# One layer of early-fusion attention on one core: the engines' orders rewritten, with the second normalisation turned one iteration later, the output product added in two parts, and the scores mostly in one batch

### What is the reference?

```python
h = einsum('bnf,of->bno', patches(x), W) + b + pos_emb        # 128 images, 16 tokens of 256
h = concatenate([h, txt], axis=1)                             # 48 tokens each
# attention: 16 heads of dimension 16 over 48 tokens, causal mask
qkv = layernorm(h) @ W_qkv + b_qkv
attn = softmax(q @ k.T * scale + mask)
h = h + (attn @ v) @ W_out + b_out
# ffn: weights rounded to -1, 0, 1; one largest value over the whole tensor
xn = layernorm(layernorm(h)) * ln_gamma + ln_beta
gamma = max(abs(xn)); beta = mean(abs(weight))
h = h + einsum('bsd,du->bsu', clip(xn * 128 / gamma), w_q) * (gamma * beta / 128)
```

### Which lines change?

All of the loops over t are written out as one list of calls for each engine, in a new order. In it:

- the turn of the second normalisation of group s - 1 (pe_turn_norm, act_norm2) stands at the start of iteration s + 1, and no longer at the end of iteration s;
- the output product is computed in two parts (rows 0 and 1 in one bank, row 2) with two residual additions, where it was three and three;
- scores 0 of an iteration come in one call for all 8 slots; the others are still two calls of four slots, which now stand side by side but for units 2 and 7;
- pe_norm and act_norm1 are one call for each half of the columns;
- VectorE writes z1 at the head of its iteration and z2 near its end.

```diff
         def pe_iteration(pe, s, par, prev, cur, nxt, emb):
...
+            if emb:
+                pe_embed(pe, s + 2, par, 0)
+            if s >= 2:
+                pe_turn_norm(pe, s - 2, 0)
+            if prev:
+                pe_values(pe, s - 1, 1 - par, 6)
+            if cur:
+                pe_scores(pe, s, par, 0, None, prev)
+            if prev:
+                pe_turn(pe, s - 1, 1 - par, 7)
+            if emb:
+                pe_embed(pe, s + 2, par, 1)
+            if nxt:
+                pe_norm(pe, s + 1, 1 - par, 0, emb)
+            if cur:
+                pe_scores(pe, s, par, 1, 0, prev)
+                pe_scores(pe, s, par, 1, 1, prev)
+            if nxt:
+                pe_norm(pe, s + 1, 1 - par, 1, emb)
+            if prev:
+                pe_values(pe, s - 1, 1 - par, 7)
+            if cur:
+                pe_scores(pe, s, par, 2, 0, prev)
+            if s >= 2:
+                pe_turn_norm(pe, s - 2, 1)
+            if cur:
+                pe_turn(pe, s, par, 0)
+                pe_scores(pe, s, par, 2, 1, prev)
+            if nxt:
+                pe_project(pe, s + 1, 1 - par, 0, 0)
+                pe_project(pe, s + 1, 1 - par, 0, 1)
+            if cur:
+                pe_values(pe, s, par, 0)
+                pe_scores(pe, s, par, 3, 0, prev)
+                pe_scores(pe, s, par, 3, 1, prev)
+            if nxt:
+                pe_project(pe, s + 1, 1 - par, 1, 0)
+            if cur:
+                pe_turn(pe, s, par, 1)
...
+            if prev:
+                pe_turn_outputs(pe, s - 1, 0)
+            if nxt:
+                pe_project(pe, s + 1, 1 - par, 1, 1)
+            if prev:
+                pe_turn_outputs(pe, s - 1, 1)
+            if cur:
+                pe_scores(pe, s, par, 4, 0, prev)
+                pe_scores(pe, s, par, 4, 1, prev)
+                pe_values(pe, s, par, 1)
+                pe_turn(pe, s, par, 2)
+            if prev:
+                pe_project_out(pe, s - 1, 0)
+            if nxt:
+                pe_project(pe, s + 1, 1 - par, 2, 0)
+            if cur:
+                pe_turn(pe, s, par, 3)
+            if prev:
+                pe_project_out(pe, s - 1, 1)
+            if cur:
+                pe_values(pe, s, par, 2)
+                pe_scores(pe, s, par, 5, 0, prev)
+                pe_scores(pe, s, par, 5, 1, prev)
+                pe_values(pe, s, par, 3)
+            if nxt:
+                pe_project(pe, s + 1, 1 - par, 2, 1)
...
-        def pe_project_out(pe, s, r):
-            if r == 0:
+        def pe_project_out(pe, s, part):
+            if part == 0:
                 pe.wait_ge(c_ev, after(s, 2, 2))
...
             elif not last(s):
-                pe.wait_ge(w_ev, after(s, 3, r))
-            for k in range(KT):
-                mm = nc.tensor.matmul(C_bank(s, 2 + r)[:, 0:E], saT[:, k, r * P:(r + 1) * P], wo_sb[:, k, :],
-                                      start=(k == 0), stop=(k == KT - 1))
+                pe.wait_ge(w_ev, after(s, 2, 1))
+            for r in (0, 1) if part == 0 else (2,):
+                for k in range(KT):
+                    mm = nc.tensor.matmul(C_bank(s, 2 + part)[:, (r % 2) * E:(r % 2 + 1) * E],
+                                          saT[:, k, r * P:(r + 1) * P], wo_sb[:, k, :],
+                                          start=(k == 0), stop=(k == KT - 1))
             mm.then_inc(w_mm, 1)
```

More of the change, by code:

```diff
@@ new lines, in pe_iteration, with pe_head @@
+            if cur:
+                pe_scores(pe, s, par, 7, 0, prev)
+                pe_turn(pe, s, par, 5)
+            if nxt:
+                pe_turn_values(pe, s + 1, 1 - par, 1)
+            if s == 0:
+                pe_columns(pe, "mean")
+            if cur:
+                pe_scores(pe, s, par, 7, 1, prev)
+                pe_values(pe, s, par, 4)
+                pe_values(pe, s, par, 5)
+                pe_turn(pe, s, par, 6)
+        def pe_head(pe):
+            pe_embed(pe, 1, 1, 0)
+            pe_embed(pe, 1, 1, 1)
+            pe.wait_ge(wq_max, 2)
+            pe_rows(pe, "weights")
+            pe_columns(pe, "weights")
+            pe_norm(pe, 0, 0, 0, True)
+            pe_norm(pe, 0, 0, 1, True)
+            pe_project(pe, 0, 0, 0, 0)
+            pe_project(pe, 0, 0, 0, 1)
+            pe_project(pe, 0, 0, 1, 0)
+            pe_project(pe, 0, 0, 1, 1)
+            pe_project(pe, 0, 0, 2, 0)
+            pe_project(pe, 0, 0, 2, 1)
+            pe_turn_values(pe, 0, 0, 0)
+            pe_turn_values(pe, 0, 0, 1)
@@ L271, in pe_scores, with pe_end @@
+        def pe_end(pe):
+            pe_turn_norm(pe, ST - 1, 0)
+            pe_turn_norm(pe, ST - 1, 1)
         def pe_scores(pe, s, par, t, part, prev):
             c, hh = t % 4, t // 4
-            if part == 0:
+            if part != 1:
                 if t == 0:
@@ L278, in pe_scores @@
                     pe.wait_ge(s_ev, after(s, 8, t - 1))
-            for slot in range(4 * part, 4 * part + 4):
+            for slot in range(SLOTS) if part is None else range(4 * part, 4 * part + 4):
                 for v in range(2):
@@ L286, in pe_scores @@
                                               start=(low == 0), stop=(low == 1))
-            if part == 1:
+            if part != 0:
                 mm.then_inc(s_mm, 1)
@@ L355, in pe_embed, with pe_norm @@
                 mm.then_inc(e_mm, 1)
-        def pe_norm(pe, s, par, emb):
-            pe.wait_ge(zz1, after(s, 3, 3))
-            for k in range(KT):
[L361 to L365, removed]
+        def pe_norm(pe, s, par, k, emb):
+            if k == 0:
+                pe.wait_ge(zz1, after(s, 3, 3))
+            A_free(pe, s, 1 + k, emb)
+            for r in range(R):
+                mm = nc.tensor.transpose(A_bank(par, 1 + k)[:, r * P:(r + 1) * P], z1[:, r, k * P:(k + 1) * P],
+                                         ident[:])
+            mm.then_inc(h_mm, 1)
         def pe_project(pe, s, par, r, ch):
@@ L428, in pe_turn_norm @@
             for r in range(R):
-                mm = nc.tensor.transpose(C_bank(s, 5 + k)[:, r * P:(r + 1) * P], z2[:, r, k * P:(k + 1) * P], ident[:])
+                mm = nc.tensor.transpose(C_bank(s, 4 + k)[:, r * P:(r + 1) * P], z2[:, r, k * P:(k + 1) * P], ident[:])
             mm.then_inc(t_mm, 1)
         def act_iteration(act, s, par, prev, cur, nxt, emb):
[L434 to L470, removed]
@@ new lines, in act_iteration @@
+            if prev:
+                act_turned(act, s - 1, 1 - par, 7)
+            if s >= 2:
+                act_norm2(act, s - 2, 0)
+            if nxt:
+                act_norm1(act, s + 1, 1 - par, 0)
+            if cur:
+                act_exp(act, s, 0)
+            if nxt:
+                act_norm1(act, s + 1, 1 - par, 1)
+            if prev:
+                act_half(act, s - 1, 1 - par, 7)
+            if cur:
+                act_exp(act, s, 1)
+            if s >= 2:
+                act_norm2(act, s - 2, 1)
@@ new lines, in act_iteration @@
+            if cur:
+                act_turned(act, s, par, 0)
+                act_turned(act, s, par, 1)
+            if prev:
+                act_outputs(act, s - 1, 0)
+            if nxt:
+                act_high(act, s + 1, 0)
+            if cur:
+                act_exp(act, s, 2)
+            if prev:
+                act_outputs(act, s - 1, 1)
+            if cur:
+                act_exp(act, s, 3)
+                act_turned(act, s, par, 2)
+                act_turned(act, s, par, 3)
+                act_exp(act, s, 4)
@@ new lines, in act_iteration @@
+            if nxt:
+                act_high(act, s + 1, 1)
+            if cur:
+                act_half(act, s, par, 3)
+                act_turned(act, s, par, 4)
+                act_exp(act, s, 5)
+            if nxt:
+                act_values(act, s + 1, 1 - par, 0)
+                act_high(act, s + 1, 2)
+            if cur:
+                act_turned(act, s, par, 5)
+                act_exp(act, s, 6)
+            if nxt:
+                act_values(act, s + 1, 1 - par, 1)
+            if cur:
+                act_turned(act, s, par, 6)
+                act_exp(act, s, 7)
@@ L472, in act_high, with act_head, act_end @@
+        def act_head(act):
+            act_norm1(act, 0, 0, 0)
+            act_norm1(act, 0, 0, 1)
+            act_high(act, 0, 0)
+            act_high(act, 0, 1)
+            act_high(act, 0, 2)
+            act_values(act, 0, 0, 0)
+            act_values(act, 0, 0, 1)
+        def act_end(act):
+            act_norm2(act, ST - 1, 0)
+            act_norm2(act, ST - 1, 1)
         def act_high(act, s, r):
@@ L484, in act_high, with act_norm1, act_turned, act_exp @@
                                  rows[:, :, D:2 * D].unsqueeze(2).to_broadcast([P, J, 2, D]), ACT.Copy).then_inc(qk_hi, 1)
-        def act_norm1(act, s, par):
-            if not (s == 0):
+        def act_norm1(act, s, par, k):
+            if k == 0 and not (s == 0):
```

(166 more changed lines are left out.)

182 lines of the change are left out of this document (45 added, 137 removed).

### Where does the old version spend its time?

How to read it: one execution, slowest core, us unless ns; L and a number is a source line. 1 busy time by engine, 2 the same in 40 slices (tenths; PEclk the granted TensorE clock), 3 DMA queues, 4 the chain that set the end, 5 groups by cost and what they waited for, 6 DMA issues and landing times.

```text
span 679.7 us, 23853 instructions
## 1 busy us (share of the span) xinstructions
PE 585.8 (86%) x10406; PEld 436.8 (64%) x10406; DVE 526.4 (77%) x984; ACT 318.0 (47%) x653; POOL 276.9 (41%) x313
## 2 busy tenths in 40 slices
PE   4479889899998989899899898998989899786497
PEld 3246667676666666667667676766676666665376
DVE  4666778887879796988787888879787978652697
ACT  0234636464555454545546374556564545532121
POOL 0145454545445362635263545444453635320000
PEclk9679999999899999999898999899989979876699
DMA  7301010101010101010100001010000000000044
GB/s 235 89 1 49 11 40 9 43 3 49 2 49 2 49 3 48 3 49 3 48 2 20 32 7 45 2 49 2 25 4 10 2 3 3 3 2 1 0 185 186
DMA packets 11848, 23.29 MB, mean 34 GB/s; under 512 B 2144, under 2 KB 5856, under 8 KB 11744
## 3 DMA queue, kind: packets, MB, share of 16 engines
q1 hardware_dynamic: 11744, 21.77, 9.7%
HBM read 13.37 MB, written 6.29 MB: 29 GB/s over the span
## 4 chain that ended last, share of the span: by engine, by line
PE 41%; DVE 35%; issue 11%; POOL 7%; ACT 3%; DMA 1%; SPq 1%; DVEq 0%; POOLq 0%; ACTq 0%
PE psA L377 6%; PE psA L352 6%; PE psO L312 6%; DVE Sm L590 5%; PE psS L283 5%; DVE qT L709 4%; PE psPC L296 4%; DVE O L618 4%; DVE z L662 4%; DVE kT L709 4%; DVE qkv L699 3%; POOL kp L563 3%; DVE mx L594 3%; PE psPC L417 3%; DVE st L714 3%
## 5 line engine op out<-in xcount | busy, mean ns | idle before, releaser
L538 POOL TENSOR_TENSOR Pr<-Sm,mx 128x384 f32<-128x384 f32 x128 | 109.7, 857 | 259.5 <-DVE mx L594 258.7
L453 ACT ACTIVATE PT<-psPC 128x384 f32<-128x384 f32 x128 | 64.4, 503 | 187.4 <-PE psPC L296 187.0
L590 DVE SCALAR_TENSOR_TENSOR Sm<-psS,small,mask 128x384 f32<-128x384 f32 x128 | 76.3, 596 | 83.2 <-PE psS L283 83.2
L377 PE MATMUL psA<-wq,hT 128*128 128x384 f16 x576 | 112.8, 335 | 19.2 <-DVE qkv L699 16.2
L312 PE MATMUL psO<-PT,vT 48*17 48x48 f32 x4096 | 114.4, 208 | 2.6 <-ACT PT L453 2.5
L312 PEld LDWEIGHTS psO<-PT,vT 48*17 48x17 f32 x4096 | 94.9, 96 | 33.1 <-issue 26.7
L283 PEld LDWEIGHTS psS<-kT,qT 32*48 32x48 f16 x4096 | 65.6, 97 | 42.5 <-issue 39.3
L296 PE MATMUL psPC<-ident,Pr 128*128 128x128 f32 x512 | 87.3, 296 | 0.0
L377 PEld LDWEIGHTS psA<-wq,hT 128*128 128x128 f16 x576 | 50.2, 100 | 54.9 <-DVE qkv L699 18.3
L283 PE MATMUL psS<-kT,qT 32*48 32x48 f16 x4096 | 82.1, 181 | 2.1 <-DVE kT L709 2.1
L594 DVE TENSOR_REDUCE mx<-Sm 128x8 f32<-128x384 f32 x128 | 70.8, 553 | 4.4
(11 more groups left out here) (102 smaller groups left out, 762.0 us busy)
## 6 DMA issues: line engine op xcount, KB each, us to landing
xp<-x_patches SPq DMA_DIRECT2D x16, 384.0 KB, 4.0
out<-H SPq DMA_DIRECT2D x16, 384.0 KB, 2.3
H<-txt_whole SPq DMA_DIRECT2D x16, 240.0 KB
H<-emb SPq DMA_DIRECT2D x32, 40.0 KB
tw_sb<-tok_w SPq DMA_DIRECT2D x1, 768.0 KB, 5.0
O<-w_qkv SPq DMA_DIRECT2D x1, 768.0 KB, 6.9
H<-emb SPq DMA_DIRECT2D x16, 48.0 KB
bq_sb<-b_qkv SPq DMA_DIRECT2D x1, 384.0 KB, 8.0
```

Of the source, the lines that this page charges most:

```text
L377: mm = nc.tensor.matmul(A_bank(par, 3 + 2 * r + ch)[:, 0:384], hT16[:, hw, k, r * P:(r + 1) * P], wq16[:, ww, k, ch * 384:(ch + 1) * 384], ...
L538: nc.gpsimd.tensor_tensor(Pr[t % 2][:, :, 0:S], Sm[t % 2][:], mx[t % 2][:].unsqueeze(2).to_broadcast([P, SLOTS, S]), ALU.subtract).then_in ...
L590: nc.vector.scalar_tensor_tensor(Sm[t % 2][:], psS[t % 2][:, :, 0:S], unscale, mask[:].unsqueeze(1).to_broadcast([P, SLOTS, S]), ALU.mult, ...
```

### How long did it take before?

| | |
|---|---|
| median of 3 runs | 679.46 us (677.69 to 679.52) |
| profiled execution | 681.56 us, span 679.7 us |
| TensorE busy | 585.8 us (86%) |
| VectorE busy | 526.4 us (77%) |
| ScalarE, GpSimd busy | 318.0 us (47%), 276.9 us (41%) |
| granted TensorE clock, mean | 0.93 of full speed |

### What did the forecast say?

TensorE was taken to pace the steady middle. Gains of 3.0 + 0.7 - 1.1 = 2.6 us over 14 iterations give 36 us, head and tail 1 us; 679.5 - 37 is 642 us, range 629 to 660.

### Did it help?

New time over old: 0.9145, so faster.

The changed kernel takes 621.14 us (median of 4 runs, 620.39 to 623.1) where the kernel before took 679.49: a ratio of 0.9145 (95% interval 0.9111 to 0.918), 58.3 us less. The profiled execution has a span of 621.3 us; TensorE is busy 559.3 us of it (90%), VectorE 516.4 us (83%).

A forecast was written before the change was run, and what follows sets the result against it.

The forecast's parts named there:

- TensorE paces the middle: Steady middle: TensorE is busy 33.7 us of a 36.8 us iteration and lacks work for only 3.0 us.
- its three waits: TensorE's waits for z2 (1.25 us each), a psA bank (1.15) and psC (0.55) all go, freeing 3.0 us an iteration.
- New stalls of 1.1 us: Each iteration: 1.1 us charged for VectorE ending its last transposes just as the next scores want them, and other in-order stalls.
- 0.7 us an iteration from the clock: Matmuls after the z2 wait lose about 1.4 us to a fallen clock; about half comes back on average.
- Scores in one batch: Scores batched in TensorE's iteration: removes nothing that is priced, with the same number of matmuls.
- One microsecond from head and tail: Outside the full iterations, little but the two-part output product changes, giving 1 us.
- 2.6 us: Net gain forecast for each of 14 full iterations: 3.0 + 0.7 - 1.1 us, 36 us in all.

The follow-up runs named there:

- the one with exchanged groups: The changed kernel with five neighbouring groups of TensorE's order exchanged in each iteration, so whole-array groups precede small-tile groups five times more: 642.25 us.

### Why was the prediction wrong?

It gave 642 us, with 629 as the lowest likely time, and 621.1 us was measured. The direction and the waits were right; the gain was forecast at 37 us and was 58. The times below are for an iteration of the steady middle, where TensorE paces the kernel: 12 of them took 432.4 us before and take 383.9 us now.

- **That TensorE paces the middle, and that its three waits would go: right.** The waits for z2, for the bank behind the bias addition and for the residual addition, 3.0 us an iteration, are all gone.
- **New stalls of 1.1 us, for VectorE's last transposes and other waits: right in size.** It was a charge and not added up from rows, so that it came out so close is in part luck; VectorE's share is half of it. The new order waits 0.5 us for the last transposes of kT, 0.35 for an exponential and 0.17 for a bank; the gap in TensorE's work fell from 3.04 to 1.14 us. Turning z2 later in the old order, and nothing else, shows how much the rest of the order mattered: the undisturbed iteration fell by 0.15 us only, as waits of 0.8 and 0.3 us and 0.2 us more on a third took the place of the 1.23.
- **0.7 us an iteration from the clock: right in size.** The prediction gave 1.4 us to the slow matmuls of one iteration and half of that back. Six of 12 iterations had lost 1.5 us each, 0.76 on average, and all of it came back. With the turn of z2 alone moved, no iteration lost clock, though waits of 1.4 and 0.8 us stayed. The Trainium skill, in "TensorE: Matmul & The Clock Gate", section "A second HAM failure mode: psum-queue depth-cycling", tells of a kernel whose short idle times between groups made the clock swing; here, in the 12 iterations, that holds for the order before alone (granted clock 0.95 where it fell), and an order with more idle time, 4.2 us an iteration, kept the full clock.
- **Scores in one batch "remove nothing that is priced, and the matmuls stay the same in number", so that TensorE's busy time gives nothing: this is the step that failed.** The number did stay (10406 in the whole kernel), but TensorE's busy time fell from 32.23 to 30.86 us an iteration at the same granted clock of 1.00, which over 12 iterations is 16.4 us of the missing 21. The cost of a matmul group depends on its neighbours. When small tiles (scores, values) follow a group on the whole 128x128 array, and again on the way back, TensorE loses time: a projection took 0.98 us with a turn behind and 1.08 with scores or values behind, half an embedding 1.29 us between two turns and 1.49 between scores and values. The old order steps from whole array to small tiles 18 times in an iteration, the new one 10 times. With 8 such steps put into the changed kernel by tiny matmuls it took 647.0 us, and 626.0 with the same 8 matmuls on the whole array: 1.40 us more busy time and 1.12 us more of each iteration for 8 steps. The Trainium skill has the rule, in "TensorEngine Tiling (Array Packing)", section "Key Properties": "Mode switching requires drain". By that rule a change of mode, not of type, costs; the runs agree, with 0.16 us for the way from a projection to a values product and back, 0.24 for an embedding and a values product, and none between two whole-array groups of 16 and 32 bits. Both durations of the projection stood in the trace of the kernel before (0.99 and 1.08 us), and the prediction left them unread.
- **One microsecond from head and tail, beside 14 full iterations: too small.** Outside the 12 iterations compared, 9.9 us went (3.9 ahead of them, 6.0 behind), where two more iterations at 2.6 us and that 1 us make 6.2. That is the rest of the miss. The two full iterations that follow the 12 gained only 2.1 us together: they took 33.3 us each at a granted clock of 0.85 and 0.86, and had taken 36.1 and 32.6 at 0.86 and 1.00. What gave the other 7.8 us, in the head and the end, was not isolated.

So the main cause of the 58.3 us is that TensorE, which paces the middle, loses less time in the new order, in three ways: over 12 iterations the shorter waits give 22.8 us, the 1.37 us of busy time that went with 8 fewer steps between whole array and small tiles 16.4, and the clock that no longer falls 9.1; together 48.3 of the 48.5 measured there. That steps cost time was tested by adding them. The waits are read from the two traces: only the later turn of z2 was tried alone, and it is open which of the other engines' new orders the rest of the shorter waits needs.

### What carries over to other kernels?

Read how long TensorE takes from the start of one group to the start of the next, sorted by what the next group is. Where small tiles and whole-array matmuls alternate, put whole with whole and small with small wherever no wait depends on it: a step in and out cost 0.16 to 0.24 us on an idle core. What is saved is saved on the whole-array groups; a values product took 0.79 us with scores behind it as well. Do it together with the waits, not ahead of them: the kernel before with values joined to scores took away 8 steps and gained nothing (683.3 us, 679.6 before), as the displaced stages made a new wait of 0.9 us and several short ones; and the wait for z2, taken away alone, came back at the next place where the same engine was late. A busy time that falls at equal clock and equal work is a finding to follow, not noise.

### What did the runs show of the hardware that was not expected?

- The step between array shapes, as above: 0.16 us in and out for a projection and a values product (1.87 us in turns, 0.99 + 0.72 in blocks), 0.24 for an embedding and a values product (3.58 and 2.62 + 0.72), measured with every other engine idle.
- Nearly all of the step's price lies on single matmuls at the seam: 0.09 us on the last whole-array matmul ahead of a small tile, the same for 16 and 32 bits, in every order that was run.
- Idle time by its sum does not tell where the clock falls. The order before, with 3.0 us of gap in an iteration, lost clock in 6 of 12; the one with values joined to scores, with 4.2 us in pieces of up to 0.9, in none. Which gap it takes was not isolated; the wait of 1.25 us for z2 is the one that all undisturbed orders lack (the one with exchanged groups has 0.3 us of it).
- 250 small scores matmuls in an unbroken row were followed by a pause of 1.67 us that no semaphore explains, and behind it the granted clock was 0.51 for 3.3 us (a projection took 2.02 us where 1.08 is usual). Rows of small tiles paused five times more in this run, for 0.28 to 1.75 us, once inside a group of 32 scores matmuls; between two of the pauses stood exactly 128. In all six cases the trace has one packet of 16 KB on the queue that loads instructions, and the pause ends 1.2 to 1.5 us after it landed (743.34 and 744.70 us in the case below). That points to matmuls so short that their instructions arrive too slowly; no run tests it. The other kernels here have at most 32 scores matmuls in a row and show no such pause in their iterations.

```profile
739.64 3.38 PE L989 MATMUL psS<-kT,qT 32*48 32x48 f16 x250
744.70 0.28 PE L989 MATMUL psS<-kT,qT 32*48 32x48 f16 x6 [1.67 <-issue]
744.91 2.09 PE L969 MATMUL psA<-wq,hT 128*128 128x384 f16 x6
746.93 0.84 PE L989 MATMUL psS<-kT,qT 32*48 32x48 f16 x32
```
